# Per-token sums of the recurrent stage: one product over 128 tokens instead of four over 32

## The chip, the cores and the metric

The kernel runs on one core of one Trainium2 chip. The metric is the device time of one execution in microseconds; lower is better. The time of the kernel before is the median of three runs.

## The reference, cut to what matters

The program is two transformer-like layers on 2 x 1024 tokens of 256 channels. The change touches only the recurrence ("time mixing") of the second layer:

```python
k, v, w, r = (tm(k), tm(v), tm(w), tm(r))        # 2 batches, 4 heads of 64 channels, 1024 tokens
def step(state, inp):
    k_t, v_t, w_t, r_t = inp
    state = (1.0 - w_t)[..., :, None] * state + k_t[..., :, None] * v_t[..., None, :]
    y_t = jnp.einsum('bhi,bhij->bhj', r_t, state)
    return (state, y_t)
```

Inside a chunk of 128 tokens this is a lower triangular matrix of weights between tokens: the weight of token u in token t is the sum over the 64 channels of a head of k_u times r_t times the decays between the two. For t = u it is the sum over channels of k_t r_t, and for t = u + 1 (u even) the sum of k_u r_(u+1) (the decay is already in r). These two are one number per token and head.

## The kernel before, in words

Channels lie on the 128 partitions (two heads of 64 in one "group"), tokens on the free axis. There are NCH = 4 groups (2 batches x 2 channel halves), each with 1024 tokens in NC = 8 chunks of CH = 128. The weights of a chunk are built in NL = 8 levels. Level 0 is the diagonal, level 1 the pairs, level l joins blocks of 2^(l-1) tokens.

- Levels 0 and 1 need one sum per token and head. VectorE forms the products (`multiply`, L1412 and L1418, tile `prod`), GpSimd writes `heads`, a 128 x 2 matrix with a one where a channel belongs to the head, and TensorE contracts the channels: `tokens_weights(l, g)`, L2361, with the products as the stationary operand and `heads` as the moving one (2 columns). Its result, one row per token, is what VectorE spreads into the tile `AD` by L2184 (level 0) and L2188 (level 1).
- Levels 2 to 5 are products of 32 tokens with 32 tokens for both heads (L2281), whose results go into `AD` by L2195; levels 6 and 7 are L2291 and L2297, taken by L2199, L2200 and L2203.
- Between levels VectorE scales the receptance by decays (`scale_r`, L1388, L1398, L1405), and GpSimd scales the keys (`scale_k`, L1374) and multiplies decays in pairs (L1360). Both may scale for level l and group g only after TensorE's product of that level and group, since it reads what they overwrite.

Each engine has its own program, written out in order by hand; engines meet at semaphores. TensorE's order is: all eight `tokens_weights` (group by group, level 0 then 1), then levels 2 to 6 with the groups inside, then level 7, the transposes of the keys (L2308) and the rest. VectorE's order is: the products of groups 2 and 3 (those of groups 0 and 1 were made in the stage before), then for each group L1405, L2184, L2188, then for each level and group the scaling (L1398) and the take (L2195). `lev_ps` counts TensorE's finished (level, group) pairs, `lev_take` VectorE's takes, `q_done` the products. The product of level 2 of group 0 waits for five takes, that of group 1 for six, and so on.

In records of the trace each of these float32 products appears as two weight loads (LDWEIGHTS, engine PEld) and two MATMULs (engine PE), except the transposes, which have one of each.

Of the kernel before, what the change touches and what calls it, by code (L numbers as in the profile page):

```python
# [1294 lines left out]
CH = 128  # L1295
NC = S // CH
SMALL = 5
QB = 32
# [653 lines left out]
def time_mix_stage(nc, m, a):  # L1952
# [12 lines left out]
    Q, TOT, b = m.Q, m.TOT, m.tot_end  # L1965
# [5 lines left out]
    heads = at("heads", [P, NH], F32, b); b += 32  # L1971
# [290 lines left out]
    def mix_tensor(pe):  # L2262
# [91 lines left out]
        def tokens_weights(l, g):  # L2354

            pe.wait_ge(q_done, 2 * g + l + 1)
            for c in range(NC):
                out = bank[2 * g + l][:, 0:NS].rearrange("p (h c) -> p h c", h=NH)[:, :, c]
                for q in range(4):
                    t = c * CH + q * QB  # L2360
                    mm = nc.tensor.matmul(out[QB * q:QB * (q + 1), :], Q[g][:, l, t:t + QB], heads[:],  # L2361
                                          start=True, stop=True)
            mm.then_inc(lev_ps, 1)

        pe.wait_ge(heads_ready, 1 + NH)
        for g in range(NCH):
            for l in range(2):
                tokens_weights(l, g)
# [596 lines left out]
```

## Time and profile before

| | us |
|---|---|
| median of 3 runs (851.98 to 855.27) | 853.58 |
| the profiled execution, its own time | 854.18 |
| its span, first to last instruction | 852.4 |
| last stage of the program, with the levels of time mixing, starts at about | 598.4 |
| L2361, first and last start | 598.8 and 612.1 |
| L2281, first and last start | 612.8 and 641.8 |

The profiled execution's 854.18 us are its span and 1.8 us around it. The stage of interest is not dominated by one engine: TensorE, VectorE and GpSimd alternate over the levels. A wait put down to "issue" is time in which an engine waited for nothing that the profile shows. "PEclk" is the clock granted to TensorE as a share of 2.4 GHz: 0.50 is 1.2 GHz and 1.00 is 2.4 GHz.

### The profile page before, as it was taken

What the parts mean: (1) busy time and instruction counts of PE and PEld (TensorE: products, weight loads), DVE (VectorE), ACT (ScalarE), POOL (GpSimd) and SP (SyncE); (2) the same over time, 40 slices, a digit from 0 to 9 for tenths busy, and PEclk for the clock granted to TensorE, in tenths of its full rate; (3) what the DMA queues carried; (4) which work ended last, traced back from release to release, by engine and by line L of the source; (5) the groups of instructions that cost most, each with busy time, mean ns of one, the idle gap of its engine ahead of it and who ended that gap; (6) DMA issues with size and microseconds to landing.
All of it is one profiled execution on the core that took longest, in us unless ns stands there. A gap on an engine that the chain in (4) does not pass through costs nothing. (4 is left out here: it accounts for less than half of the span.)

```text
span 852.4 us, 17938 instructions
## 1 busy us (share of the span) xinstructions
PE 779.5 (91%) x6593; PEld 554.9 (65%) x6593; DVE 700.9 (82%) x1116; ACT 541.4 (64%) x990; POOL 326.2 (38%) x283
## 2 busy tenths in 40 slices
PE   3999999999999999999989999999566889999996
PEld 2885455545454455553378888887555888999874
DVE  5788899999999999889867666577899886666486
ACT  4547788888788888888854334453838644666442
POOL 5441444346543564020010000014798670444340
PEclk9985899999999999999999999999597999999998
DMA  6497432222122222200049000000105323444342
GB/s 243 170 222 248 117 91 53 53 53 53 34 52 53 50 49 51 45 17 16 15 134 207 1 1 11 3 1 14 62 5 217 117 89 61 123 132 126 124 154 75
DMA packets 67542, 71.15 MB, mean 83 GB/s; under 512 B 32288, under 2 KB 53920, under 8 KB 67072
## 3 DMA queue, kind: packets, MB, share of 16 engines
q1 hardware_dynamic: 63440, 59.41, 26.7%
q0 software_dynamic: 3408, 9.38, 3.1%
q8 instruction: 54, 0.88, 0.5%
q10 hardware_dynamic: 608, 1.21, 0.4%
q14 instruction: 32, 0.26, 0.1%
HBM read 40.47 MB, written 27.41 MB: 80 GB/s over the span
## 5 line engine op out<-in xcount | busy, mean ns | idle before, releaser
L766 ACT ACTIVATE probs_t<-psum 128x512 f32<-128x512 f32 x512 | 273.7, 599 | 67.9 <-PE psum L877 67.2
L788 DVE TENSOR_REDUCE row_max<-psum 128x1 f32<-128x1024 f32 x232 | 272.4, 1217 | 15.7 <-PE psum L864 14.0
L864 PE MATMUL psum<-KS,QS 48*128 48x512 f32 x488 | 200.0, 525 | 5.2 <-DVE row_max L788 1.5
L877 PE MATMUL psum<-QS,KS 50*128 50x512 f32 x512 | 198.8, 468 | 1.2 <-ACT probs_t L766 1.0
L700 POOL TENSOR_TENSOR lut_sum<-lut_sum,lut_tmp 128x1080 f32<-128x1080 f32 x45 | 112.2, 2494 | 136.9 <-DVE lut_tmp L811 136.9
L877 PEld LDWEIGHTS psum<-QS,KS 50*128 50x128 f32 x512 | 84.3, 190 | 120.0 <-ACT probs_t L766 111.1
L864 PEld LDWEIGHTS psum<-KS,QS 48*128 48x128 f32 x488 | 135.4, 325 | 25.7 <-DVE row_max L788 21.3
L889 PE MATMUL psum<-probs_t,VS 128*32 128x512 f32 x1024 | 139.5, 618 | 0.4
L2517 POOL DMA_INDIRECT y_rows<-y_slot,ids x39 | 37.4, 959 | 61.9 <-ACT y_slot L2580 61.6
L811 DVE TENSOR_SCALAR lut_tmp<-lut_idx,lut 128x1080 f32<-128x1080 int32 x60 | 47.4, 792 | 0.4
L1275 POOL TENSOR_TENSOR rstd<-var_eps,minus_half 128x4 f32<-128x4 f32 x8 | 8.3, 1042 | 99.5 <-DVE var_eps L1270 99.5
L889 PEld LDWEIGHTS psum<-probs_t,VS 128*32 128x32 f32 x1024 | 20.9, 109 | 33.1 <-ACT probs_t L766 19.4
L493 PE MATMUL psum<-xTh,ffn_l 128*128 128x512 f32 (+1 forms) x80 | 31.6, 396 | 2.3 <-DVE f_h L1135 2.3
L1080 ACT ACTIVATE f_silu<-psum 128x512 f32<-128x512 f32 (+1 forms) x24 | 14.3, 596 | 28.1 <-PE psum L495 28.1
L1374 POOL TENSOR_TENSOR key<-key,tot 128x512 f32<-128x512 f32 x24 | 28.9, 1217 | 7.7 <-PE psum L2281 6.5
L494 PE MATMUL psum<-xTl,ffn_h 128*128 128x512 f32 (+1 forms) x80 | 31.7, 397 | 0.0
L495 PE MATMUL psum<-xTh,ffn_h 128*128 128x512 f32 (+1 forms) x80 | 31.4, 392 | 0.0
L2676 DVE TENSOR_TENSOR xt_l<-psum,xt_h 128x256 fp32r<-128x256 f32 x39 | 16.5, 424 | 17.5 <-ACT xt_h L2587 17.3
L1087 ACT ACTIVATE f_hh<-f_h 128x512 fp32r<-128x512 f32 (+1 forms) x24 | 15.2, 631 | 24.3 <-DVE f_h L1135 21.2
L2580 ACT ACTIVATE y_slot<-psum,w_tile 128x256 f32<-128x256 f32 x39 | 18.5, 474 | 16.4 <-PE psum L2833 16.4
L2281 PE MATMUL psum<-recept,key 128*32 128x64 f32 x1024 | 19.2, 238 | 10.5 <-issue 9.9
L620 POOL TENSOR_TENSOR ctxT<-ctxT,rec_b 128x1024 f32<-128x1024 f32 x4 | 10.5, 2621 | 45.3 <-DMA rec_b<-rec_rows 45.3
(331 smaller groups left out, 1878.9 us busy)
## 6 DMA issues: line engine op xcount, KB each, us to landing
KS<-k_rows SPq DMA_DIRECT2D x31, 192.0 KB, 4.4
QS<-q_rows SPq DMA_DIRECT2D x31, 192.0 KB, 4.8
x_rows<-zero_rows SPq DMA_DIRECT2D x1, 4992.0 KB, 19.1
x_slot<-x_rows SPq DMA_DIRECT2D x39, 128.0 KB, 2.2
m_raw<-experts_w SPq DMA_DIRECT2D x2, 2432.0 KB, 13.3
q_rows<-part SPq DMA_DIRECT2D x8, 512.0 KB, 5.2
y_token<-y_rows SPq DMA_DIRECT2D x8, 512.0 KB, 7.4
x_tok<-x SPq DMA_DIRECT2D x4, 512.0 KB, 7.5
```

What stands on the lines that cost most here:

```text
L493: nc.tensor.matmul(out, ll, rh, start=start and i == 0, stop=False)
L494: nc.tensor.matmul(out, lh, rl, start=False, stop=False)
L495: mm = nc.tensor.matmul(out, lh, rh, start=False, stop=stop and i == n - 1)
L700: nc.gpsimd.tensor_tensor(w, w, wtmp[:, slot % 2, :], ALU.add).then_inc(lut_add, 1)
L766: nc.scalar.activation(pt[:, k % NPT, :], ring(k)[:], ACT.Exp, scale=float(E) ** -0.5).then_inc(p_ready, 1)
L788: nc.vector.tensor_reduce(out, m.psum[:, j:j + 2, :], AX_XY, ALU.max).then_inc(max_done, 1)
L811: nc.vector.tensor_scalar(wsum[:, cols] if v == 0 else wtmp[:, slot % 2, :], idx[:, cols], float(v), lut[:, v:v + 1], ALU.is_equal, ALU.mu ...
L864: mm = nc.tensor.matmul(bank[pair(k) + h], QS[n % NQK][rows(g, NROW), :] .rearrange("r (p c) -> r c p", c=NTT)[:, st], keys, start=True, s ...
L877: nc.tensor.matmul(ring(k)[:], KS[n % NQK][rows(g, NAUG), t * P:(t + 1) * P], QS[n % NQK][rows(g, NAUG), half * BLK:(half + 1) * BLK], sta ...
L889: nc.tensor.matmul(OB[32 * j:32 * (j + 1), :], m.VS[:, bb * NTT + t, kv, :], pt[:, k % NPT, :], start=(t == 0), stop=(t == NTT - 1)).then_ ...
L1374: nc.gpsimd.tensor_tensor(k[:, :, 0, :], k[:, :, 0, :], t[:, :, 1].unsqueeze(2).broadcast_to([P, S // (2 * s), s]), ALU.mult).then_inc(k_d ...
L2517: nc.gpsimd.indirect_dma_start(m.y_rows, bass.IndirectOffsetOnAxis(ap=ids[:, j:j + 1], axis=0), yo[:, j % 4, :], None).then_inc(ys_out[j % ...
```

## The change

The four products of a chunk, each with 32 tokens as stationary columns and each writing 32 output partitions, become one with 128 tokens as stationary columns and 128 output partitions. The moving operand is the same 128 x 2 matrix, the result is the same, and the place in TensorE's program, the semaphores and every other engine's program are as before. Per level and group there are 8 products instead of 32; over the stage 64 instead of 256.

```diff
@@ def tokens_weights(l, g):
             for c in range(NC):
                 out = bank[2 * g + l][:, 0:NS].rearrange("p (h c) -> p h c", h=NH)[:, :, c]
-                for q in range(4):
-                    t = c * CH + q * QB
-                    mm = nc.tensor.matmul(out[QB * q:QB * (q + 1), :], Q[g][:, l, t:t + QB], heads[:],
-                                          start=True, stop=True)
+                mm = nc.tensor.matmul(out, Q[g][:, l, c * CH:(c + 1) * CH], heads[:], start=True, stop=True)
             mm.then_inc(lev_ps, 1)
```

## Rows read from the trace of the kernel before

**Rows 1.** The page: span and busy time of each engine.

```profile
span 852.4 us, 17938 instructions
PE 779.5 (91%) x6593; PEld 554.9 (65%) x6593; DVE 700.9 (82%) x1116; ACT 541.4 (64%) x990; POOL 326.2 (38%) x283
```

**Rows 2.** VectorE's waits from 612 to 662 us: total, times, longest.

```profile
DVE recept L1405 <- PE psum L2297: 0.4, 1, 0.4
```

**Rows 3.** VectorE in order of time: start, length, what.

```profile
610.71 0.73 DVE L2188 COPY_PREDICATED AD<-masks,psum 128x512 f32<-128x512 int32 x1
...
612.10 0.68 DVE L2184 TENSOR_TENSOR AD<-psum,diag 128x512 f32<-128x512 f32 x1
612.88 0.75 DVE L2188 COPY_PREDICATED AD<-masks,psum 128x512 f32<-128x512 int32 x1
...
614.11 0.69 DVE L2184 TENSOR_TENSOR AD<-psum,diag 128x512 f32<-128x512 f32 x1
614.90 0.74 DVE L2188 COPY_PREDICATED AD<-masks,psum 128x512 f32<-128x512 int32 x1
615.53 1.74 DVE L1398 TENSOR_TENSOR recept<-tot,recept 128x1024 f32<-128x1024 f32 x1
```

**Rows 4.** TensorE in order of time, in brackets the idle time before.

```profile
598.85 2.95 PE L2361 MATMUL psum<-heads,prod 128*32 128x2 f32 x206 [3.63 <-POOL heads L2029]
604.54 1.89 PE L2361 MATMUL psum<-heads,prod 128*32 128x2 f32 x128 [2.74 <-issue]
608.00 1.89 PE L2361 MATMUL psum<-heads,prod 128*32 128x2 f32 x128 [1.57 <-issue]
611.45 0.86 PE L2361 MATMUL psum<-heads,prod 128*32 128x2 f32 x50 [1.57 <-issue]
612.83 6.01 PE L2281 MATMUL psum<-recept,key 128*32 128x64 f32 x202 [0.52 <-DVE AD L2184]
...
622.92 2.13 PE L2281 MATMUL psum<-recept,key 128*32 128x64 f32 x127 [1.79 <-issue]
```

**Rows 5.** GpSimd's first scaling of keys that waits for L2281.

```profile
614.88 1.31 POOL L1374 TENSOR_TENSOR key<-key,tot 128x512 f32<-128x512 f32 x1 [2.23 <-PE psum L2281]
```

**Rows 6.** The page's queues: TensorE's instructions come by q8 (packets, MB, share).

```profile
q8 instruction: 54, 0.88, 0.5%
```

**Rows 7.** TensorE in time order at the full clock: eight token-stationary products, eight transposes.

```profile
540.08 1.85 PE L1879 MATMUL psum<-gate_w,x_norm_t 128*128 128x8 f32 x16
...
668.90 1.09 PE L2308 MATMUL psum<-ident,key 128*128 128x128 f32 x8
```

**Rows 8.** Weight loads from 692 to 695 us; the clock rises at about 693.7.

```profile
692.56 0.33 PEld L495 LDWEIGHTS psum<-wout_h,ty_h 128*128 128x128 f32 x1
692.78 0.33 PEld L493 LDWEIGHTS psum<-wout_h,ty_l 128*128 128x128 f32 x1
...
694.04 0.19 PEld L494 LDWEIGHTS psum<-wout_l,ty_h 128*128 128x128 f32 x1
```

**Rows 9.** TensorE from 690 us: transposes and products at the half clock.

```profile
690.61 1.94 PE L2145 MATMUL psum<-ident,m_xa 128*128 128x128 f32 x8 [3.26 <-DVE m_xa L1993]
...
693.41 0.42 PE L495 MATMUL psum<-wout_h,ty_h 128*128 128x256 f32 x1
```

**Rows 10.** Stretches: PE, PEld, DVE, ACT, POOL busy, PEclk, DMA share, GB/s.

```profile
60.00:70.00 10.00, 10.00 (x31) 8.09 (x31) 9.06 (x31) 8.12 (x15) 1.00 (x4) 0.50 0.82 209
...
598.90:601.50 2.60, 2.60 (x199) 2.60 (x203) 2.53 (x3) 2.55 (x3) 2.60 (x3) 0.50 0.67 171
...
615.00:618.00 3.00, 2.92 (x109) 2.74 (x108) 3.00 (x4) 2.74 (x4) 2.14 (x2) 0.50 0.03 5
619.00:625.00 6.00, 4.07 (x254) 3.74 (x254) 6.00 (x7) 0.00 (x0) 6.00 (x6) 1.00 0.02 5
625.00:642.00 17.00, 9.21 (x572) 8.28 (x567) 17.00 (x20) 10.31 (x9) 14.03 (x20) 1.00 0.02 4
```

**Rows 11.** TensorE around level 7, in order of time.

```profile
655.86 0.21 PE L2297 MATMUL psum<-recept,key 64*64 64x64 f32 x1 [2.59 <-issue]
```

## The prediction, made before the changed kernel was run

> **What bounds the kernel now.** I read the page first, for the engines' shares: TensorE has records over 91% of the 852.4 us and VectorE over 82% [rows 1]. That says nothing about this stage, so I went to the stretch in which the changed line runs, from 598.4 us on, engine by engine in order of time.
>
> VectorE is the engine to watch. From its first instruction of the stage it runs without a gap worth naming through its products, then L1405, L2184 and L2188 for the four groups, then the scaling and the take of each level; neighbours in [rows 3] begin where the one before ends (614.11, 614.90, 615.53), none with an idle time in brackets, up to L1398 at 615.53, the scaling of level 2. From 625 to 642 us it is busy 17.00 of 17.00 us [rows 10], and the only wait that it has from 612 to 662 us is one of 0.4 us for TensorE at level 7 [rows 2]. So from 598 to 662 us the end is set by VectorE; TensorE and GpSimd have slack, and the question is how much of it the change uses.
>
> TensorE does L2361 in bursts: 206 records at 598.85, 128 at 604.54, 128 at 608.00, 50 at 611.45, then L2281 from 612.83 [rows 4]. Inside a burst a record takes 1.89 / 128 = 14.8 ns. Between bursts it is idle for 2.74, 1.57 and 1.57 us, put down to "issue", and later gaps fall every 127 or 128 records too, as that of 1.79 us ahead of 622.92. 128 records are 128 loads and 128 MATMULs, 256 instructions; the instruction queue q8 moved 54 packets with 0.88 MB, 16 KB each [rows 6], which is 256 instructions of 64 bytes. I read the gaps as TensorE waiting for its next block of instructions, with one block due each 3.46 us (604.54, 608.00, 611.45). So L2361 costs 512 x 14.8 ns = 7.6 us of work and 5.9 us of gaps, 13.5 us together, ending at 612.3. This end is early enough: L2184 of group 3 begins at 614.11 and L2188 of group 3 at 614.90, without waiting [rows 3], and L2281 starts when VectorE has released its bank, not when L2361 has ended (0.52 us of waiting for L2184 [rows 4]).
>
> **What the change takes away.** 192 of 256 products, 384 of 512 pairs of records, 768 instructions: three blocks of 256. q8 should move 51 packets. The 128 pairs that are left are covered by the instructions already on the chip when the stage starts (206 pairs ran without a gap [rows 4]), so all three gaps, 5.9 us, go. Since exactly three blocks go, the later block borders stay at the same places of the program, as that inside level 7, where the gap is 2.59 us [rows 11]; the worth of losing that one would be at most the 0.4 us that VectorE waits there [rows 2]. All this is TensorE time that VectorE does not wait for: it is worth nothing.
>
> **What it adds.** Each remaining pair now loads 128 stationary columns, where it loaded 32. The nearest row for it is L1879: tokens stationary, 128 x 128, 8 moving columns, float32, at the full clock. Its 16 records take 1.85 us [rows 7]. A MATMUL record there is 0.26 us long, so 15 steps take about 1.6 us: 107 ns per pair. With so few moving columns this is the time of the load, and it is seven times the 14.8 ns of a 32-column pair. The four small products of a chunk evidently overlap each other, for 59 ns per four; the large one gives that up.
>
> L2361 does not run at the full clock, though. From 598.9 until after 618 us the granted clock is 0.50, that is 1.2 GHz [rows 10]. What a load of 128 columns costs there: transposes take 1.94 us for eight at the half clock [rows 9] and 1.09 us at the full clock [rows 7], and the loads in front of the output products last 0.33 us at the half clock and 0.19 us at the full one [rows 8]. Those at the half clock start 0.22 us apart (692.56, 692.78) [rows 8]. So the spacing of 128-column loads at the half clock is bounded from above by 0.22 us (if 2 moving columns don't lengthen it; 8 did not at the full clock) and from below by the 0.107 us of the full clock. I take 0.213, twice 0.107, because transposes and loads both lengthened with the clock; a sum of load lengths (128 x 0.33) is excluded, since loads overlap in [rows 8].
>
> The Trainium skill has a rule that speaks against the change: in TensorEngine Tiling (Array Packing), Key Properties, tiles of the array operate independently, and different tiles can load weights and multiply in parallel. The 59 ns for four products beside 107 ns or more for one agree with it.
>
> **The sum.** 128 pairs x 0.213 us = 27.3 us. L2361 starts at 598.85 as before, since it waits for `heads`, and ends at 626.1, not at 612.3. Order by group, 16 pairs per level and group, 3.4 us: level 1 of group 1 is ready at 612.5 (VectorE now reads it at 610.7), level 0 of group 2 at 615.9 (612.1), level 1 of group 2 at 619.3 (612.9), level 0 of group 3 at 622.7 (614.1), level 1 of group 3 at 626.1 (614.9). So VectorE begins to wait at group 1 and waits ever longer. Queued behind each wait are its next L1405 and L2184, and at the end L1398 of level 2. L1398 needs L2281's first 64 records as well; those stand behind L2361 on TensorE. Before, 2.05 us passed between the start of L2281 and the first release by it, GpSimd at 614.88 [rows 4, 5]. Now: 626.1 + 2.05 = 628.2, against 615.53 [rows 3]. VectorE is late by 12.7 us, and as it had no slack up to 662 us, it does not catch up. L2188 of group 3 (626.1 + 0.74) is out of the way before 628.2. GpSimd and ScalarE wait on the same counters and move along.
>
> Own time of the profiled execution 854.2 + 12.7 = 866.9 us. It lies 0.6 us over the median of the runs, so against the median I get 853.6 + 12.7 = **866.3 us**. What follows the stage is moved, not changed; where the clock falls and rises there can shift by some microseconds, worth about 1 to 2 us either way, as half clock against full cost 0.85 us for eight transposes [rows 7, 9]. Range of this case alone: 864.3 to 869.
>
> **The rivals.**
>
> *The clock comes back early.* TensorE would be occupied without gaps from 598.85 on, which it was not before. After L2281's start at 612.83 the clock came back between 618 and 619 us [rows 4, 10], after about 5.8 us; in [rows 9] after 3.1 us. If the new L2361 counts like those, then after 5.8 us 27 pairs are done, and the other 101 take 101 x 0.107 = 10.8 us: end at 615.5, first release of L2281 about 1.3 us later (it now runs at the full clock), 616.8 against 615.53: +1.3 us, 854.9 us. What decides is a return before about 609 us; then the delay is under 4.3 us. For it: the loads keep the engine at work. Against it: a MATMUL now brings 2 columns per 213 ns, less than anything else in the trace, and records alone do not bring the clock back: from 60 to 70 us TensorE has them over all 10.00 us and the clock is 0.50 throughout [rows 10].
> The Trainium skill, in TensorE: Matmul & The Clock Gate, What's actually happening, has the clock follow how busy the engine has been; if loads are busy time in that sense, this is the case.
>
> *A load takes 0.107 us at either clock.* Then L2361 takes 128 x 0.107 = 13.7 us and ends at 612.5, as now, by gaps changed into loads; L2281 starts at 612.8 as now, and the time stays at 853.6 us. The point that decides: VectorE is late at all from 16.7 us less 2.05 us over 128 pairs, 0.114 us per pair, and by 4.3 us from 0.148. For it: no row has such a load bound by itself at the half clock. Against it: [rows 8] and the transposes.
> The same page of the Trainium skill, LDWEIGHTS, gives columns / 1.2 in ns, 107 ns for 128 columns, with no clock in the formula; by it the sum would be this one, as an estimate.
>
> *Faster through the blocks.* 5.9 us of gaps and three blocks go. It would count only where TensorE is waited for, and up to 662 us that is 0.4 us. For a gain over 4.3 us the gaps of later stages would have to go as well, and the borders do not move.
>
> **How the numbers follow.** Half clock to the end of L2361 with loads of 0.213 us: 62%. Clock back early: 20%. Loads of 0.107 us: 12%. Loads between, half of them over the bound of 0.148 us: 4%. Faster: 2%. I call a change under 0.5%, 4.3 us, none, which is about what a measurement of this kernel can tell. Slower: 0.62 + 0.02 = 0.64. Same: 0.20 + 0.12 + 0.02 = 0.34. Faster 0.02. The range must reach the second and third case: 853.0 to 869.0; the likeliest case's own range stands above.
>
> **What would show it.** In the trace after: L2361 with 128 records over about 27 us, evenly 0.213 us apart and with no gap "issue"; loads of about 0.33 us; the granted clock at 0.50 until L2281 has run for a while, near 632 us; VectorE waiting for L2361 at L2184 and L2188 of groups 1 to 3, some 11 to 13 us together; L1398 first at about 628; q8 with 51 packets. An L2361 of 16 to 17 us with a clock of 1.00 in it would be the first rival; one of 13.7 us at 0.50 the second. I would be wrong in the size if VectorE made up time later on, which needs slack behind 642 us that I have not seen.

## The result and the profile after

| | before | changed |
|---|---|---|
| median of 10 runs, us | 852.65 (850.09 to 855.27) | 866.91 (858.83 to 867.93) |
| ratio, 95% interval | | 1.015 (1.0122 to 1.0178) |
| profiled execution, us | 854.18 | 867.32 |
| span, us | 852.4 | 865.5 |
| from the first record of the sums to VectorE's first L1398, us | 615.53 - 598.85 = 16.68 | 628.68 - 599.28 = 29.40 |
| from that L1398 to the end of the span, us | 236.9 | 236.8 |

The last two rows of the table are the reading of the two traces in short: all of the difference lies between the start of the per-token sums and the first scaling of level 2 (12.7 us), and what follows is as long as before to 0.1 us. The remaining 0.4 us of the 13.1 us between the spans was there before the sums began (599.28 against 598.85).

TensorE in order of time in the changed kernel, the answer to [rows 4]; L2359 is the changed line:

```profile
599.28 27.47 PE L2359 MATMUL psum<-heads,prod 128*128 128x2 f32 x128 [3.64 <-POOL heads L2029]
626.68 5.51 PE L2281 MATMUL psum<-recept,key 128*32 128x64 f32 x200
```

The four bursts and the three gaps between them are now one piece without a gap, 27.47 us for 128 pairs of records. Their starts are 0.213 us apart: 127 steps, and the last record's own 0.35 us. The line's own instructions, with their least, median and greatest length in ns, and who waited for them:

```profile
L2359 PEld LDWEIGHTS psum<-heads,prod x128: 289/333/338, 599.3 to 626.3; 128*128 128x128 f32 x128
L2359 PE MATMUL psum<-heads,prod x128: 352/352/375, 599.3 to 626.4; 128*128 128x2 f32 x128
...
  DVE AD L2188: 7.1, 3
  DVE AD L2184: 4.2, 2
```

A load lasts 0.333 us, as the half-clock loads of [rows 8] did. VectorE's instructions, the answer to [rows 3]; the brackets are what is new:

```profile
613.13 0.73 DVE L2188 COPY_PREDICATED AD<-masks,psum 128x512 f32<-128x512 int32 x1 [1.62 <-PE psum L2359]
...
616.54 0.69 DVE L2184 TENSOR_TENSOR AD<-psum,diag 128x512 f32<-128x512 f32 x1 [2.12 <-PE psum L2359]
619.96 0.73 DVE L2188 COPY_PREDICATED AD<-masks,psum 128x512 f32<-128x512 int32 x1 [2.72 <-PE psum L2359]
...
623.37 0.69 DVE L2184 TENSOR_TENSOR AD<-psum,diag 128x512 f32<-128x512 f32 x1 [2.12 <-PE psum L2359]
626.79 0.74 DVE L2188 COPY_PREDICATED AD<-masks,psum 128x512 f32<-128x512 int32 x1 [2.72 <-PE psum L2359]
628.68 1.23 DVE L1398 TENSOR_TENSOR recept<-tot,recept 128x1024 f32<-128x1024 f32 x1 [1.15 <-PE psum L2281]
```

VectorE now waits six times, 7.1 + 4.2 + 1.2 = 12.5 us, and each of its four takes from 616.54 on comes 3.4 us after the one before, the time of TensorE's 16 pairs. By stretches (PE, PEld, DVE, ACT, POOL busy, granted clock, DMA share, GB/s), the answer to [rows 10]:

```profile
602.00:610.00 8.00, 8.00 (x40) 8.00 (x39) 7.83 (x8) 6.85 (x8) 6.74 (x5) 0.50 0.26 99
610.00:626.00 16.00, 16.00 (x77) 16.00 (x77) 5.49 (x8) 6.91 (x7) 2.52 (x4) 0.50 0.00 1
...
633.00:640.00 7.00, 3.89 (x249) 3.49 (x241) 7.00 (x7) 0.71 (x2) 7.00 (x8) 1.00 0.02 5
```

From 610 to 626 us TensorE is busy by its records throughout, VectorE 5.49 us of 16, and the clock stays at 0.50 (1.2 GHz); it is at 1.00 from 633 us on, where VectorE is again busy without a break. The instruction queue, as in [rows 6], and the stop inside level 7, as in [rows 11]:

```profile
q8 instruction: 51, 0.84, 0.4%
```

```profile
668.26 0.21 PE L2297 MATMUL psum<-recept,key 64*64 64x64 f32 x1 [2.11 <-issue]
```

Three blocks of instructions have gone, and the later block border is where it was.

### The profile page after: what moved, and what is told of

Read it like the earlier page. It is cut to its first block and busy times, and to the rows that moved or that the text cites. A ratio compares the mean times of both kernels' runs of the same rounds, so it can differ in the third digit from the quotient of the medians.

```text
span 865.5 us, 17170 instructions
## 1 busy us (share of the span) xinstructions
PE 800.8 (93%) x6209; PEld 576.5 (67%) x6209; DVE 701.2 (81%) x1116; ACT 541.7 (63%) x990; POOL 329.6 (38%) x283
## 5 line engine op out<-in xcount | busy, mean ns | idle before, releaser
L1374 POOL TENSOR_TENSOR key<-key,tot 128x512 f32<-128x512 f32 x24 | 31.5, 1330 | 20.2 <-PE psum L2281 18.6
L2359 PE MATMUL psum<-heads,prod 128*128 128x2 f32 x128 | 27.5, 352 | 3.6 <-POOL heads L2029 3.6
L2359 PEld LDWEIGHTS psum<-heads,prod 128*128 128x128 f32 x128 | 27.4, 333 | 3.8 <-POOL heads L2029 3.8
```

What stands on the lines that cost most here:

```text
L2359: mm = nc.tensor.matmul(out, Q[g][:, l, c * CH:(c + 1) * CH], heads[:], start=True, stop=True)
```

## The experiments

Theory A: a pair of the new products is as long as one 128-column load at the half clock, VectorE waits for it, and the clock stays low because the loads with two columns streamed behind them don't bring it back. Theory B, the rival on the clock: the number of columns streamed has nothing to do with it. A further rival was that the loss comes from elsewhere, by the layout or the instruction blocks. The times of an experiment are compared with runs of the kernel before on the same chip (852.84 us median for the first four, 852.59 us for the last three). The program ahead of the sums differs by up to 4 us between executions (last section), so the length from the first record of the sums to VectorE's first L1398, read in each kernel's own trace, tells more than the total:

| kernel | sums, us | to L1398, us | median, us | ratio to before, 95% |
|---|---|---|---|---|
| before | 13.5 | 16.7 | 852.6 to 852.8 | |
| changed | 27.5 | 29.4 | 866.9 | 1.015 (1.012 to 1.018) |
| cols2 (control) | 27.0 | 28.9 | 862.4 | 1.012 (1.008 to 1.016) |
| cols64 | 27.3 | 29.2 | 863.2 | 1.012 (1.007 to 1.017) |
| cols128 | 17.0 | 18.1 | 853.1 | 1.000 (0.997 to 1.004) |
| half_width | 13.5 | 16.7 | 854.0 | 1.001 (0.998 to 1.004) |
| two_groups | 16.9 | 20.4 | 856.1 | 1.004 (1.002 to 1.007) |
| warm_first | 23.4 | 25.3 | 866.2 | 1.016 (1.011 to 1.021) |
| after_again | 27.5 | 29.4 | 866.1 | 1.014 (1.009 to 1.018) |

**The control, cols2.**

```diff
-                out = bank[2 * g + l][:, 0:NS].rearrange("p (h c) -> p h c", h=NH)[:, :, c]
+                out = bank[2 * g + l][:, 2 * c:2 * c + 2]
```

(and VectorE reads the 16 columns in the order chunk, head)

> The changed kernel with another order of the 16 result columns in a bank (chunk, head instead of head, chunk), read by VectorE with one more dimension; the moving operand still has 2 columns. It is the control for the next two kernels. My theory (L2361 is 128 pairs, each as long as a 128-column load at the half clock) expects no difference from the changed kernel: about 866 us, L2361 lasting 27.4 us at a granted clock of 0.50, VectorE waiting some 12.5 us for it and for L2281. If the layout alone mattered, VectorE's L2184 and L2188 would be longer than 0.68 and 0.75 us.

The sums take 27.0 us and VectorE waits 6.6 + 4.2 + 1.1 = 11.9 us for them and for L2282 (the old L2281). Its L2185 and L2189 (the old L2184 and L2188) are 0.68 to 0.69 and 0.73 to 0.76 us long, as before. So the layout is innocent. The 0.45 us by which the sums are shorter than in the changed kernel lie in their first half microsecond: the granted clock is still 1.00 from 596.10 to 596.60 us, and 0.50 from there to 602 us. The total, 862.4 us, is lower than the 866 expected; in its trace the sums begin at 596.10, 3 us earlier than in the changed kernel.

**cols64 and cols128: the same loads with more columns streamed.** The edit is shown against the control.

```diff
-    heads = at("heads", [P, 2], F32, b)
+    heads = at("heads", [P, 128], F32, b)      # or 64
...
-                out = bank[2 * g + l][:, 2 * c:2 * c + 2]
+                out = bank[2 * g + l][:, 2 * c:2 * c + 128]      # or 64
```

> As the control, but the moving operand has 64 columns (62 of them zeros, whose results are overwritten or never read), so that a MATMUL streams more behind the same loads. If a load of 128 columns at the half clock sets the pace and what is streamed is hidden behind it, pairs stay 0.213 us apart as long as the clock stays low. Theory A, the clock follows what MATMULs stream and not the loads: the clock may or may not come back at this half dose; if it does, L2361 is 16 to 20 us long and the time 855 to 860 us, if not it is 27.4 us and 866 us. Theory B, the low clock has nothing to do with the number of moving columns: 27.4 us and 866 us, here and with 128 columns.

> As the control, with 128 moving columns (126 of them zeros, results overwritten or unread): 64 times the streaming for the same 128 loads. Theory A expects the clock to come back at 3 to 7 us into L2361, the rest of the pairs 0.107 to 0.12 us apart, L2361 16 to 18 us long, and the time 854 to 858 us, faster than the changed kernel although TensorE does more. Theory B expects 27.4 us or more and 866 us or more. If stream and load don't overlap, pairs are over 0.3 us apart at the half clock and the time is higher than 866 us until the clock is back.

With 64 columns nothing changes: 27.25 us for 128 pairs, 0.213 us apart, at a clock of 0.50 but for the first few pairs (0.52 on average from 596.2 to 602 us). Thirty-two times the columns are hidden entirely behind the same loads, so the pace at the half clock is that of the load. With 128 columns, TensorE in order of time, and then the same kernel's stretches:

```profile
598.55 17.02 PE L2360 MATMUL psum<-heads,prod 128*128 128x128 f32 x128 [3.74 <-POOL heads L2029]
615.50 3.09 PE L2282 MATMUL psum<-recept,key 128*32 128x64 f32 x202
```

```profile
599.00:602.00 3.00, 3.00 (x16) 3.00 (x16) 2.93 (x4) 2.93 (x4) 2.42 (x3) 0.50 0.86 245
602.00:605.00 3.00, 3.00 (x21) 3.00 (x21) 2.96 (x2) 2.93 (x4) 2.96 (x2) 0.71 0.39 165
605.00:609.00 4.00, 4.00 (x38) 4.00 (x37) 3.86 (x6) 2.94 (x4) 3.37 (x3) 1.00 0.02 4
609.00:615.00 6.00, 6.00 (x56) 6.00 (x56) 5.27 (x9) 5.88 (x6) 3.25 (x4) 1.00 0.00 0
```

Between 602 and 605 us the clock goes from 0.50 to 1.00, and from then on the pairs come 0.112 us apart. The counts in the stretches include records cut by their ends, so a stretch divided by its count gives too little; the difference of the last two stretches, 2.00 us and 18 records, gives 0.111. The sums take 17.0 us instead of 27, VectorE waits 1.1 us for them and 0.3 us for the next products, and the median is that of the kernel before, with 126 needless columns per product. Theory B expected 27.4 us and 866 us here and falls. The second rival of the prediction falls with it: the same loads are 0.213 us apart at one clock and 0.112 us at the other. What the clock follows is not shown beyond this: it stayed at the half level with 2 and with 64 columns behind each load and came back with 128, in one trace of each; the totals of ten runs with 128 columns (848.1 to 857.7 us) lie below all four with 64 (859.1 to 864.9 us).

**half_width: two products of 64 tokens.**

```diff
-                for q in range(4):
-                    t = c * CH + q * QB
-                    mm = nc.tensor.matmul(out[QB * q:QB * (q + 1), :], Q[g][:, l, t:t + QB], heads[:],
+                for q in range(2):
+                    t = c * CH + q * 2 * QB
+                    mm = nc.tensor.matmul(out[2 * QB * q:2 * QB * (q + 1), :], Q[g][:, l, t:t + 2 * QB], heads[:],
```

> The kernel before with two products of 64 tokens in place of four of 32 (two strips of the output side by side, 256 pairs in all, 512 instructions fewer than before). If two 64-column loads overlap each other as four 32-column loads do, a pair takes 0.213 / 2 / 2 = 0.053 us at the half clock, L2361 lasts 13.7 us and ends near 612.5, and the time is that of the kernel before, 853 us within 1.5. If only strips of 32 overlap, a pair takes 0.107 us, L2361 is 27 us long and the time 866 us.

```profile
598.00 13.50 PE L2361 MATMUL psum<-heads,prod 128*64 128x2 f32 x256 [3.63 <-POOL heads L2029]
611.99 6.72 PE L2281 MATMUL psum<-recept,key 128*32 128x64 f32 x320 [0.49 <-DVE AD L2184]
```

256 pairs in 13.50 us, 0.053 us each. A 64-column load alone would be 0.107 us apart by half of 0.213 (an estimate, no run has it alone), so two of them ran beside each other. There are no gaps by "issue" inside, L2281 waits for L2184 as in [rows 4] (0.49 against 0.52 us), and the time is that of the kernel before within its uncertainty. This kernel has longer loads in the place of the 5.9 us of gaps, and its sums last as long as before, so it does not say by itself what a gap costs; no run takes the gaps away alone. That they cost nothing follows from [rows 3], where VectorE runs on without idle time up to L1398, and cols128 shows the slack that this leaves: its sums are 3.5 us longer than before (17.0 against 13.5 us) and L1398 comes only 1.4 us later (18.1 against 16.7 us).

**two_groups: half of the dose.**

```diff
+                if g < 2:
+                    mm = nc.tensor.matmul(out, Q[g][:, l, c * CH:(c + 1) * CH], heads[:], start=True, stop=True)
+                    continue
                 for q in range(4):
```

> Products of 128 tokens for groups 0 and 1 alone, four of 32 for groups 2 and 3: half of the dose, and fewer instructions than before (320 pairs in place of 512). Arithmetic of my theory: 64 pairs x 0.213 us = 13.7 us, then 256 pairs x 0.0148 us = 3.8 us. If instructions come in blocks of 128 pairs, the next one ready 3.5 us after a border is crossed, the borders after 78 and 206 pairs: the first is crossed near 614.2 counted from a start at 598.85 less 1.5, so a gap of about 1.6 us follows at the second and one of about 1.5 us inside the first group of level 2. From the start of the products to VectorE's first scaling of level 2 it was 16.7 us before and 29.4 us after; I expect 22.5 us and a time of 859 us, 5 to 6 us over the kernel before. Without the blocks (a rival for what the idle time is) 19.5 us and 856 us. If VectorE's waiting did not carry over to the end (the loss comes from elsewhere), the time would be within 1 us of one of the two kernels.

```profile
596.84 13.38 PE L2360 MATMUL psum<-heads,prod 128*128 128x2 f32 x64 [3.64 <-POOL heads L2029]
610.15 3.60 PE L2364 MATMUL psum<-heads,prod 128*32 128x2 f32 x256
613.59 0.63 PE L2281 MATMUL psum<-recept,key 128*32 128x64 f32 x13
615.51 6.48 PE L2281 MATMUL psum<-recept,key 128*32 128x64 f32 x253 [1.29 <-issue]
```

64 large pairs take 13.4 us and 256 small ones 3.6, as expected. Of the two gaps that I expected at block borders one was there, 1.29 us after L2281's 13th pair (64 + 256 + 13 = 333, the border expected at 334). The one at pair 206 was not: 20.4 us to L1398, between my 22.5 with two gaps and 19.5 with none. The expectation let the next block be asked for when its border is executed. In the trace of DMA packets a transfer of q8 begins at 608.9 us, when 59 pairs had started; the pair at the border, the 79th, starts at 610.35 us. So the block was asked for at least 19 pairs ahead of execution. In the changed kernel the transfer begins at 612.1 us, with 60 pairs started, 3.9 us ahead of the 79th; in the kernel before, where the 79th pair starts at 599.90 us, it begins at 602.2 us, behind it. The time, 856.1 us, is 3.5 us over the kernel before, and the way to L1398 is 3.7 us longer: VectorE's lateness carries over to the end at half the dose too. In all nine traces it is 235.7 to 237.9 us from this L1398 to the end of the span, so one to one holds to about 1 us either way.

**warm_first: the clock at full when the sums begin.**

```diff
+        for i in range(6):
+            nc.tensor.matmul(bank[7], m.ident1[:], m.ident1[:].unsqueeze(1).broadcast_to([P, 4, P]), start=True, stop=True)
         pe.wait_ge(heads_ready, 1 + NH)
```

> The changed kernel with six products of 128 x 512 float32 columns of a constant ahead of the sums, whose results are never read, so that the clock is back at full when the first 128-token product starts, some 7 to 8 us later than in the changed kernel. Theory A, the clock follows what the MATMULs stream: it falls again 3 to 7 us into the 128-token products, which then last 21 to 25 us in all, and the time is 867 to 871 us. Theory B, loads count as work and hold a clock that is full: the products last 13.7 us at a clock of 1.00 and end about 6 us earlier than in the changed kernel, and the time is 858 to 860 us.

TensorE in order of time, then two stretches:

```profile
596.06 7.08 PE L2363 MATMUL psum<-ident 128*128 128x512 f32 x12 [3.23 <-PEq L125]
602.98 23.40 PE L2359 MATMUL psum<-heads,prod 128*128 128x2 f32 x128
```

```profile
603.00:607.50 4.50, 4.50 (x42) 4.50 (x40) 4.03 (x6) 3.44 (x4) 3.87 (x3) 0.97 0.00 0
608.50:626.00 17.50, 17.50 (x83) 17.50 (x84) 4.67 (x7) 5.96 (x6) 1.21 (x3) 0.50 0.00 1
```

In the first 4.5 us the clock is 0.97 on average and the pairs come 0.11 us apart; then it falls, with TensorE busy in its records the whole time, and the other pairs come 0.21 us apart. So loads of 128 columns with 2 columns streamed behind them neither bring the clock back (changed kernel) nor hold it (here). The sums take 23.4 us. They begin 6.9 us after TensorE's first record of the stage and are 4.1 us shorter, so 2.8 us should be left against the changed kernel; the medians of four runs each, 866.2 and 866.1 us, are too coarse to show it, and 866.2 lies just under the 867 to 871 expected.

**after_again: the changed kernel once more.**

> The changed kernel once more, on the same chip as the two others. Its ten runs before lay between 858.8 and 867.9 us, more apart than a single mechanism with fixed durations explains. Expected by my theory: products 27.3 us long at a clock of 0.50 in this profile too, 29 us from their start to VectorE's first scaling of level 2, whatever the total; a lower total would then come from the stages ahead (where the products start at 596 in place of 599 us) or behind. If instead the clock comes back inside the products in some executions, the products are shorter in a faster execution.

```profile
600.04 27.46 PE L2359 MATMUL psum<-heads,prod 128*128 128x2 f32 x128 [3.65 <-POOL heads L2029]
```

The profiled execution was again one of the longer ones (867.9 us of 862.0 to 867.9). The sums are as long as in the first trace to 0.01 us and the way to L1398 is 629.44 - 600.04 = 29.40 us in both. That the sums are equally long in the changed kernel's executions near 860 us is likely, not shown; cols2, with the same loads, has sums of 27.0 us in an execution of 862.6 us.

## Why the prediction was right

**The forecast**, 866.3 us against a median of 866.91, with the case that had the largest chance. For the profiled execution it said 866.9 us; it was 867.32, and 0.4 us of that lies ahead of the sums. That the median came so near is in part luck: the start of the sums differs by up to 4 us between executions (last section), and cols2 and cols64, with the same delay, had medians of 862.4 and 863.2 us.

**VectorE is the bound up to 662 us.** Right, and it is the step on which all hangs: VectorE made late by 12.7 or 3.7 us moved the end by as much (changed, two_groups), and sums 3.5 us longer cost it only 1.4 us (cols128). That case is the first rival come true, which had put L1398 1.3 us later.

**What goes.** 768 instructions, three blocks of q8 (54 to 51), all gaps in the sums. Right. That the later borders stay in place held for the one inside level 7 (2.59 us before, 2.11 us after).

**The load of 128 columns.** The term was right and the way to it was not, so here luck helped. 0.213 us was measured at the half clock (changed, cols64), and the sum of 27.3 us was 27.47. But it was got by doubling 0.107 us for the full clock, and that is an average over L1879's 15 steps, of which the first is 0.028 us and the others 0.112 us by the start times in its trace; cols128 and warm_first have 0.112 us at the full clock too. The half clock costs 1.9 times as much, not twice: twice 0.112 us would have given 28.5 us for the sums, 1.2 us more. The 14.8 ns of a 32-column pair were read too long in a like way: a burst of 128 with the last record's 0.19 us taken off has 127 steps of 13.4 ns, so four pairs take 53 ns and not 59. The rule on tiles of the array was borne out by a second width: two products of 64 tokens overlap as four of 32 do.

**The clock.** The case with 62% was that it stays at the half level until L2281 has run. It did; it was back at 1.00 before 633 us, where I had said near 632. I argued it from "fewer columns per time than anything else" and from records alone not sufficing [rows 10], and gave 20% to the other case; cols128 and warm_first show that the argument was the right one and not only the outcome: with the same loads, more columns streamed brought the clock back. The argument had no measure, though, of how many would do it. The Trainium skill (TensorE: Matmul & The Clock Gate, What's actually happening) has the clock follow how busy the engine has been. If being busy is read from the records, the trace disagrees, since PEld and PE had records in all 17.50 us of warm_first's last stretch at a clock of 0.50, and the measurement decides.

**VectorE's waits.** 11 to 13 us for the sums from group 1 on: 7.1 + 4.2 = 11.3 us. It is VectorE's lateness that grows from take to take; the waits themselves do not grow ever longer but, after a first of 1.62 us, alternate between 2.12 and 2.72 us. L1398 at 628.2 less 598.85, 29.4 us after the start: 29.40.

**What I did not see** is the spread. My range for the likeliest case alone, 864.3 to 869, was missed by 4 of the 12 executions on record (858.8 to 863.2). And in two_groups my model of the instruction blocks, good enough to say which gaps go, put one gap where none was, since it left out that the sequencer runs ahead of execution.

## What to carry to other kernels

When the moving operand is only a few columns wide, a product costs its weight load; then several narrow strips side by side (per pair of records at the half clock, four of 32 tokens in 53 ns, two of 64 in 107) beat one full-width load (213 ns at that clock, 112 at the full one), although they are more instructions. Count the pair at the clock that will be granted there, and ask whether the new instructions can still bring it back. And a gap on an engine that nobody waits for is room, not loss: here it was large enough for the loads of two 64-token products per chunk and too small for those of one of 128.

## What the runs showed of the hardware that I had not expected

- **Idle-looking work hidden behind a load can be a gain.** 126 columns of zeros streamed behind each load made the sums 10 us shorter (17.0 against 27.0 us), since the clock came back between 602 and 605 us; 62 columns of zeros did nothing (27.3 us).
- **The sequencer's lead.** With pairs of 0.213 us the transfer of the next block of instructions began 18 and 19 pairs ahead of the border (changed, two_groups), and the gaps of [rows 4] vanish; with pairs of some 13 ns it began behind the border, and they are there.
- **The start of the sums** lies between 596.1 (cols2) and 600.0 us (after_again) in the traces, with the same program ahead of it. One difference between those two traces is the clock in the attention stage, from 89.5 to 92 us. First after_again, then cols2, columns as above:

```profile
89.50:92.00 2.50, 2.50 (x13) 0.79 (x14) 2.15 (x3) 1.04 (x2) 0.27 (x1) 0.50 0.10 14
```

```profile
89.50:92.00 2.50, 2.50 (x18) 1.25 (x18) 2.50 (x4) 2.06 (x4) 1.20 (x1) 1.00 0.10 6
```

The clock is back at full in cols2 and not yet in after_again. The nine traces fall in line: this stretch has a clock of 1.00 where TensorE's stage begins at 596.1 to 596.8 us (cols2, cols64, warm_first, two_groups), 0.93 in half_width (598.0 us), and 0.50 to 0.55 in the other four (598.6 to 600.0 us). Those four also have 0.69 to 0.72 from 214 to 220 us, where the five have 1.00. The changed kernel's four executions of 858.8 to 863.2 us have a mean clock of 0.948 to 0.953, its eight of 866.3 to 867.9 us one of 0.942 to 0.947. That the clock in the earlier stages makes the two groups in the totals is likely, but was not tested.
